# Layer 0 of a four-layer decoder stack: the attention of four batches as a pipeline with two PSUM rings

### What does this kernel compute?

```python
def _L0_xattn_ref(decoder_input, encoder_output, W_q, W_k, W_v, W_o, b_o):
    Q = (decoder_input @ W_q).reshape(B, Sd, HEADS, HEAD_DIM)
    K = (encoder_output @ W_k).reshape(B, Se, HEADS, HEAD_DIM)
    V = (encoder_output @ W_v).reshape(B, Se, HEADS, HEAD_DIM)
    scores = jnp.einsum('bqhd,bkhd->bhqk', Q, K) / jnp.sqrt(jnp.float32(HEAD_DIM))
    attn = jax.nn.softmax(scores, axis=-1)
    out = jnp.einsum('bhqk,bkhd->bqhd', attn, V).reshape(B, Sd, E)
    return out @ W_o + b_o
...
x = x + jnp.tanh(g_xattn[0]) * _L0_xattn_ref(_layernorm(x, axis=-1), ctx_1024, ...)
x = x + jnp.tanh(g_ffn[0]) * _L0_ffn_ref(_layernorm(x, axis=-1), ...)      # one mixed 128x128 matrix
x = x + jnp.tanh(g_xattn[1]) * _L1_xattn_ref(ctx_1024, _layernorm(x, axis=-1))   # distances, then a DTW recurrence
```

### What was edited?

Raw scores of batch b+1 are issued between the shifted scores of batch b. Banks 0 to 2 form a ring that projections, raw scores, turned maxima and the norm's transposes of layer 0 take in a fixed order; banks 3 to 5 form a ring for the shifted scores; banks 6 and 7 take the rest. Both kinds of scores go in eight steps of two banks, maxima and exponentials in pieces of one bank (512 columns). `qk` exists twice. GpSimd's splitting of the context into `c3` and one copy into `Dun` come after the norms of batch 1, where they came before those of batch 0. Distances are issued by batch and by bank, three banks of batches 0 and 1 and of batch 2 inside the last batch. The layer norms of layer 0, the mixing of `weff` and `binarised` change place on VectorE. The core of the diff (lines that only move a bank number, and many removed lines, are left out):

```diff
+RING = ["ln"] + [f"p{j}" for j in range(NJ)] + [f"r{u}" for u in range(10)] + ["t0"] + [f"r{u}" for u in range(10, 16)] + ["t1"]
+def ring(b, item):
+    return b * len(RING) + RING.index(item)
+def unit(u):
+    return u // 8, u // 4 % 2, u % 4
...
+            qks = [qk, early("qk2", [P, NJ, 2, S])]
...
             for b in range(B):
                 inv_std(1, b)
                 inv_std(2, b)
+                if b == 1:
+                    pool.wait_ge(s["ld_cx"], 32)
+                    halves = (cx[:].rearrange("p (b t) d -> p b t d", t=T)[:, :, 0, :], cxr[:])
...
+                    pool.tensor_copy(c3[:, 2], crem).then_inc(s["c3_s"], 1)
+                    pool.wait_ge(s["c3_s"], 1)
+                    pool.wait_ge(s["ld_lane"], 112)
+                    pool.tensor_copy(Dun[:, LAGMAX:LAGMAX + H, 0], lane0[:, 0:1].broadcast_to([P, H])).then_inc(s["padded"], 1)
...
+            def bank(b, item):
+                g = ring(b, item)
+                if g >= 3:
+                    pb, pk = divmod(g - 3, len(RING))
+                    kind, n = RING[pk][0], RING[pk][1:]
+                    if kind == "l":
+                        pe.wait_ge(s["ln_yT"], nth_T(0, pb))
+                    elif kind == "p":
+                        pe.wait_ge(s["q0_s"], NJ * pb + int(n) + 1)
+                    elif kind == "r":
+                        pe.wait_ge(s["s_m"], 16 * pb + int(n) + 1)
+                    else:
+                        pe.wait_ge(s["qm_s"], 2 * pb + int(n) + 1)
+                return g % 3
...
-            def raw_scores(n):
-                (jp, t), half = divmod(n // 2, T), n % 2
+            def raw_scores(b, n):
+                if n % 4 == 0:
+                    pe.wait_ge(s["q0_s"], NJ * b + 2 * (n // 4) + 2)
+                at = [bank(b, f"r{u}") for u in (2 * n, 2 * n + 1)]
                 for jj in range(2):
-                    for i in range(2 * half, 2 * half + 2):
+                    for d in range(2):
+                        jp, t, i = unit(2 * n + d)
                         r = slice(32 * i, 32 * (i + 1))
-                        j = 2 * jp + jj
-                        mm = pe.matmul(PS[:, 2 * (n % 2) + i % 2, jj * S:(jj + 1) * S],
-                                       qk[r, j, 0, t * P:(t + 1) * P], qk[r, j, 1, :], start=True, stop=True)
+                        mm = pe.matmul(PS[:, at[d], jj * S:(jj + 1) * S], qks[b % 2][r, 2 * jp + jj, 0, t * P:(t + 1) * P],
+                                       qks[b % 2][r, 2 * jp + jj, 1, :], start=True, stop=True)
                 mm.then_inc(s["s_p"], 1)
...
-            def shifted_scores(b, u):
-                jp, t = divmod(u, T)
-                at_ = 4 * (1 - u % 2)
+            def shifted_scores(b, n):
+                g = 16 * b + 2 * n
+                if n % 4 == 0:
+                    pe.wait_ge(s["qm_s"], 2 * b + n // 4 + 1)
+                if g >= 2:
+                    pe.wait_ge(s["st_e"], g - 1)
                 for jj in range(2):
-                    if u == 0 and jj:
-                        turn_maxima(b, 1, 0)
-                    j = 2 * jp + jj
-                    for i in range(NI):
+                    for d in range(2):
+                        jp, t, i = unit(2 * n + d)
                         r8 = slice(32 * i, 32 * i + 2 * NJ)
-                        pe.matmul(PS[:, at_ + i, jj * S:(jj + 1) * S], sel[r8, j, :], mT[r8, jp, :],
+                        pe.matmul(PS[:, 3 + (g + d) % 3, jj * S:(jj + 1) * S], sel[r8, 2 * jp + jj, :], mT[r8, jp, :],
                                   start=True, stop=False)
-                    for i in range(NI):
+                    for d in range(2):
+                        jp, t, i = unit(2 * n + d)
                         r = slice(32 * i, 32 * (i + 1))
-                        mm = pe.matmul(PS[:, at_ + i, jj * S:(jj + 1) * S], qk[r, j, 1, t * P:(t + 1) * P],
-                                       qk[r, j, 0, :], start=False, stop=True)
+                        mm = pe.matmul(PS[:, 3 + (g + d) % 3, jj * S:(jj + 1) * S],
+                                       qks[b % 2][r, 2 * jp + jj, 1, t * P:(t + 1) * P],
+                                       qks[b % 2][r, 2 * jp + jj, 0, :], start=False, stop=True)
                 mm.then_inc(s["st_p"], 1)
...
             def weigh(b, jp):
+                pe.wait_ge(s["st_e"], 16 * b + 8 * (jp + 1))
+                if jp:
+                    pe.wait_ge(s["uT_s"], 2 * b + 1)
+                else:
+                    pe.wait_ge(s["v_s"], b + 1)
...
+            pe.wait_ge(s["cst_v"], 1)
+            pe.wait_ge(s["ld_w0"], 112)
+            pe.wait_ge(s["cxT_s"], 3)
+            normed(0)
+            for j in range(NJ):
+                project(0, j)
             norms()
+            for n in range(5):
+                raw_scores(0, n)
+            turn_maxima(0, 0)
+            for n in range(5, 8):
+                raw_scores(0, n)
             for b in range(B):
...
+                n = b + 1
+                value(b)
+                shifted_scores(b, 0)
+                turn_maxima(b, 1)
+                if n < B:
+                    normed(n)
+                shifted_scores(b, 1)
+                if n < B:
+                    project(n, 0)
+                shifted_scores(b, 2)
+                if n < B:
+                    project(n, 1)
                 if b:
                     ln_T(1, b - 1)
...
+                shifted_scores(b, 3)
+                if n < B:
+                    project(n, 2)
+                    project(n, 3)
                 if b:
                     adapt(b - 1)
+                shifted_scores(b, 4)
+                if n < B:
+                    raw_scores(n, 0)
                 else:
+                    distances(0, 0, 1)
+                shifted_scores(b, 5)
+                weigh(b, 0)
+                if n < B:
+                    raw_scores(n, 1)
+                else:
+                    distances(0, 2)
+                shifted_scores(b, 6)
+                if b:
+                    ln_T(2, b - 1)
+                if n < B:
+                    raw_scores(n, 2)
+                else:
+                    distances(1, 0)
+                shifted_scores(b, 7)
+                if n < B:
+                    raw_scores(n, 3)
+                else:
+                    distances(1, 1, 2)
+                if b == 0:
                     pe.wait_ge(s["weff_s"], 1)
...
+                    pe.transpose(PS[:, 7, 0:P], weff[:], ident[:]).then_inc(s["weffT_p"], 1)
                 weigh(b, 1)
...
+                if n < B:
+                    raw_scores(n, 4)
+                    turn_maxima(n, 0)
                 else:
...
+                    distances(2, 0)
+                back(b)
+                if n < B:
+                    raw_scores(n, 5)
+                else:
+                    distances(2, 1)
+                turn(b)
+                if n < B:
+                    raw_scores(n, 6)
+                else:
+                    distances(2, 2)
+                finish(b)
+                if n < B:
+                    raw_scores(n, 7)
+            for b in range(B - 1):
+                lane_norms(b)
+                distances(b, 3)
             ln_T(1, B - 1)
             adapt(B - 1)
...
             ln_T(2, B - 1)
...
+            lane_norms(B - 1)
+            distances(B - 1, 0, 1, 2, 3)
...
+            def weights(b, n):
+                act.wait_ge(s["st_p"], 8 * b + n + 1)
+                for u in (2 * n, 2 * n + 1):
+                    jp, t, i = unit(u)
+                    act.activation(pT[:, t, 2 * NI * jp + i:2 * NI * (jp + 1):NI, :],
+                                   PS[:, 3 + (16 * b + u) % 3, :].rearrange("p (j q) -> p j q", j=2),
+                                   ACT.Exp, scale=HD ** -0.5).then_inc(s["st_e"], 1)
...
+            for j in range(NJ):
+                projected(0, j)
             act.wait_ge(s["aa_p"], 1)
             copy(aab[:], PS[:, 6, 0:H]).then_inc(s["aa_s"], 1)
+            turned_maxima(0, 0)
             for b in range(B):
...
+                n = b + 1
+                values(b)
+                weights(b, 0)
+                turned_maxima(b, 1)
+                if n < B:
+                    ln_yT(0, n)
+                weights(b, 1)
+                if n < B:
+                    projected(n, 0)
+                weights(b, 2)
+                if n < B:
+                    projected(n, 1)
                 if b:
                     ln_yT(1, b - 1)
...
+                weights(b, 3)
+                if n < B:
+                    projected(n, 2)
+                    projected(n, 3)
+                weights(b, 4)
+                weights(b, 5)
+                turned(b, 0)
+                weights(b, 6)
                 if b:
                     columns(b - 1)
+                weights(b, 7)
+                if b == 0:
+                    act.wait_ge(s["weffT_p"], 1)
```

(149 more changed lines are left out.)

140 lines of the change are left out of this document (29 added, 111 removed).

### What does the profiler show before the change?

The page is one execution under the profiler, slowest core; times in us unless marked ns, Lnnn a source line. Parts: engine busy times, 40 slices in busy tenths (PEclk is TensorE's granted clock), DMA queues, the critical chain, the costliest instruction groups (busy, mean ns, idle before and its releaser), DMA issues.

```text
span 563.7 us, 7098 instructions
## 1 busy us (share of the span) xinstructions
PE 342.0 (61%) x2385; PEld 264.9 (47%) x2385; DVE 397.6 (71%) x1546; ACT 149.4 (27%) x293; POOL 45.6 (8%) x67
## 2 busy tenths in 40 slices
PE   2764878797885200000230169999999984488596
PEld 2543546464474100000220159989898962155474
DVE  2687827778226499999469764678999799968620
ACT  2251263441514200000020035355554511022021
POOL 2046000000000000000000002500000000010100
PEclk9956859576797555555585569999999997559895
DMA  5150000000090420000220000000000000000000
GB/s 126 38 157 0 1 1 2 0 2 1 6 292 2 160 55 1 1 1 0 85 38 5 0 0 2 1 2 0 2 1 1 1 2 0 1 0 1 10 10 19
DMA packets 14405, 14.47 MB, mean 26 GB/s; under 512 B 2522, under 2 KB 11040, under 8 KB 14112
## 3 DMA queue, kind: packets, MB, share of 16 engines
q1 hardware_dynamic: 13656, 13.74, 8.3%
q10 hardware_dynamic: 712, 0.27, 0.3%
HBM read 10.60 MB, written 2.81 MB: 24 GB/s over the span
## 4 chain that ended last, share of the span: by engine, by line
PE 45%; DVE 28%; issue 19%; ACT 4%; DMA 2%; POOL 1%; ACTq 0%; SPq 0%; DVEq 0%; POOLq 0%
PE PS L782 10%; PE PS L794 9%; DVE Z L1248 4%; ACT big L1020 3%; PE PS L844 2%; PE PS L555 2%; DVE y L1197 2%; PE PS L876 2%; PE PS L887 2%; PE PS L621 2%; DVE acc L1684 2%; PE PS L484 2%; DVE weff L1352 1%; DVE junk L1482 1%; DVE x L1203 1%
## 5 line engine op out<-in xcount | busy, mean ns | idle before, releaser
L1132 ACT ACTIVATE Z<-PS,b1c 128x256 f32<-128x256 f32 x128 | 53.6, 470 | 50.8 <-PE PS L782 49.9
L782 PE MATMUL PS<-yT,big 128*128 128x256 f32 x256 | 62.2, 387 | 1.9 <-ACT yT L952 1.9
L794 PE MATMUL PS<-big,Z 128*128 128x128 f32 x512 | 62.6, 276 | 0.0
L794 PEld LDWEIGHTS PS<-big,Z 128*128 128x128 f32 x512 | 61.2, 192 | 1.6
L712 PE MATMUL PS<-identb,Dun 128*128 128x128 bf16 x16 | 1.9, 313 | 91.6 <-issue 91.6
L782 PEld LDWEIGHTS PS<-yT,big 128*128 128x128 f32 x256 | 47.1, 194 | 8.3 <-ACT yT L952 3.0
L712 PEld LDWEIGHTS PS<-identb,Dun 128*128 128x128 bf16 x16 | 1.7, 166 | 91.9 <-issue 91.9
L1203 DVE SCALAR_TENSOR_TENSOR x<-PS,gate,x 128x256 f32<-128x256 f32 x20 | 9.6, 481 | 45.7 <-PE PS L587 23.7
L1248 DVE TENSOR_REDUCE Z<-PS 128x4 f32<-128x1024 f32 x32 | 37.9, 1218 | 5.1 <-PE PS L521 4.8
L952 ACT ACTIVATE Z<-PS 128x512 fp32r<-128x512 f32 (+3 forms) x36 | 18.5, 525 | 72.1 <-PE PS L528 39.7
L431 POOL TENSOR_TENSOR rstd<-veps,halfc 128x2 f32<-128x2 f32 x16 | 11.2, 699 | 323.3 <-DVE veps L1189 323.3
(11 more groups left out here) (284 smaller groups left out, 754.8 us busy)
## 6 DMA issues: line engine op xcount, KB each, us to landing
big<-in_L_ffn_W SPq DMA_DIRECT2D x1, 2048.0 KB
dD<-Dun SPq DMA_DIRECT2D x1, 1071.0 KB, 6.8
Dw<-dD SPq DMA_DIRECT2D x1, 1071.0 KB
dC<-Cw SPq DMA_DIRECT2D x1, 632.0 KB, 2.9
dD<-Dun SPq DMA_DIRECT2D x1, 527.0 KB, 2.7
x<-in_x SPq DMA_DIRECT2D x1, 512.0 KB, 4.1
cx<-in_ctx SPq DMA_DIRECT2D x1, 512.0 KB, 5.4
ads<-in_L_ffn_W SPq DMA_DIRECT2D x8, 64.0 KB
```

What stands on the lines that cost most here:

```text
L782: mm = pe.matmul(PS[:, 2 + 2 * (n % 2) + c // 2, (c % 2) * S:(c % 2 + 1) * S], w1[:, e, c * P:(c + 1) * P], yT[:, b, :], start=True, stop= ...
L794: mm = pe.matmul(PS[:, 6 + n % 2, t * D:(t + 1) * D], hT[:, CH * (n % 2) + c, t * P:(t + 1) * P], w2[:, e, c, :], start=(c == 0), stop=(c ...
L1132: last = act.activation(hT[:, CH * (n % 2) + c, :], PS[:, 2 + 2 * (n % 2) + c // 2, (c % 2) * S:(c % 2 + 1) * S], ACT.Relu, bias=b1c[:, e ...
```

### What were the times without the change?

| what | value |
|---|---|
| time, median of 3 | 567.06 us |
| profiled execution: its own time, its span | 565.48 us, 563.7 us |
| PE busy over the span | 342.0 us (61%) |
| DVE, ACT, POOL busy over the span | 397.6, 149.4, 45.6 us |
| granted clock of TensorE, mean | 0.747 |
| chain that ended last | PE 45%, DVE 28%, issue 19%, ACT 4% |
| layer 0 up to the last distance operation on the chain | 181.8 us |

### What was predicted before the run?

TensorE was taken as the nearest bound, idle or slow beside VectorE and ScalarE. Savings of 12 us from three batches, 5 us from the first, and some 5 less 2 from distances sum to 20 us: 547 us, range 533 to 560.

### Faster or slower?

The edit cost 2.0% of the run time.

The kernel after the change takes 577.72 us (median of 4 runs, 576.05 to 581.85) against 566.71 us for the kernel before in the same sessions: a ratio of 1.0204, 95% interval 1.0145 to 1.0263. It is slower, by 1.5 to 2.6%. The profiled execution took 577.48 us, its span is 575.7 us, 12.0 us more than before.

What follows compares the result with a forecast made beforehand.

Steps and rivals of the forecast that it cites:

- a PE load of 26 to 30 us: Layer 0, one batch: estimated TensorE busy time after the change, against 28.3 us of 33.3 before.
- a period near 29 us: Layer 0, batch to batch: overlapping TensorE with maxima and exponentials cuts 33.3 us, saving 4 us in each of three batches.
- the halved row groups: Layer 0 shifted scores: two row groups at a time, not four, put at 2 to 3 us more PE.
- 0.84 and 0.54: Granted TensorE clock read between 80 and 120 us of the kernel before; no term for a change in it.
- Batch 0 was to lose 5 us less to VectorE beside GpSimd: First batch of layer 0: norm and weff steps lose less time on VectorE beside GpSimd, 5 us net.
- GpSimd's work came back a batch later: Layer 0: GpSimd's splitting of the context moves a batch later and takes back part of the first batch's gain.
- The maxima and exponentials in halves: Layer 0: pieces of 512 columns pay their fixed part more often, estimated 1 us and 2.5 us a batch.
- The distances: End of layer 0: first batches' distances run inside the last batch, some 5 us saved, less 2 for the part left over.
- The way to the other side: Layer 0: VectorE's three-bank ring holds up TensorE each half step; period 33 us, added work remains, 572 us; slower given 0.06.

### Why was the prediction wrong?

The prediction was 547 us, in 533 to 560, from a saving of 20 us. Measured were 577.72 us, 11 us more than before.

**The main cause.** TensorE became the engine that everything waits for, and the change raised its time: between two batches it was busy 34.0 us of a period of 37.5 us, against 27.3 of 33.3 before, and ScalarE stood 24.2 us over layer 0 before its exponentials, waiting for TensorE, where it had stood 1.5 us. Two things raised it. The shifted scores run on two groups of 32 rows in place of four: sixteen products took four starts 0.21 us apart, now eight do. And the same projections and weighings ran at a lower granted clock, 0.64 in the period for 0.71. With the selection products (the 8-row products that subtract the maximum) left out of the changed kernel, which brings the shifted scores back to as many starts as before, TensorE was busy 25.5 us, the period was 30.4 us, and the kernel took 561.08 us in place of 577.72: 16.6 us less and 1.3% under the kernel before. The same edit in the kernel before gave 0.4% (566.17 against 567.78 us); there TensorE's time fell by 1.7 us and not 8.5, and the steps stood beside exponentials of 1.88 us. How the 16.6 us divide between fewer starts and the higher clock is not shown, and that four row groups inside the pipeline would give the same was not tried.

**The step that failed** is the estimate of TensorE's load: "a PE load of 26 to 30 us" and so "a period near 29 us", 4 us saved in each of three batches. It failed twice. By the prediction's own terms, 28.3 us busy and 2 to 3 us more for the halved row groups, the load was 30.3 to 31.3 us, above its own range, and left 2 to 3 us to be saved at best. And the clock was put at nothing: TensorE's busy time was carried over as if it stayed the same at any place. Measured were 34.0 us. This table is for one batch; an entry is the time in which a record of the step ran, each instant counted once:

| TensorE time in one batch, us | before | after | without selection products | projections in one group |
|---|---|---|---|---|
| shifted scores | 5.3 | 8.1 | 5.1 | 8.2 |
| projections | 3.7 | 7.9 | 6.1 | 5.7 |
| weighing | 5.6 | 7.2 | 5.6 | 5.6 |
| TensorE busy, period | 27.3, 33.3 | 34.0, 37.5 | 25.5, 30.4 | 28.7, 34.4 |
| granted clock | 0.71 | 0.64 | 0.78 | 0.75 |

The halved row groups added 2.8 us, as estimated; the projections added 4.2 us and the weighing 1.6 us with not one product more. At the half clock throughout, the eight steps would have cost 4.6 us more than the four: 16 starts of 0.21 us, and four times the 0.3 us by which a step (1.15 us) is longer than its four starts. That the pipeline itself gains is seen where TensorE has less to do: without the selection products, with 25.5 us of load, its period between these two batches was 30.4 us, near the 29 that were forecast, and the kernel before without the same products had 33.1 us with a load of 25.6.

**The clock.** The prediction read 0.84 and 0.54 and made no term of it. It depends on what runs when. Before, the projections came behind the weighing, and from 86 to 90 us, while most of them ran, the granted clock was 1.00. After, they stand between steps of 8-row and 32-row products, and from 68.46 to 83.40 us the clock is 0.50 although TensorE never rests. The Trainium skill, "TensorE: Matmul & The Clock Gate", in its section "Loop structure matters more than you think", says that matmuls issued back to back keep the clock up. The traces differ: in these 14.94 us back to back was not enough. That the place of the projections matters is shown by putting them in one group: 5.7 us of TensorE and not 7.9, and two periods shorter by 2.7 and 3.1 us. But the kernel took 577.29 us, the time of the changed one, since the next period was 1.7 us longer and the last stretch 1.8 us. So the clock is shown as a large part of TensorE's longer time, and the gain of that order as one that did not last.

**What held, in part.** Batch 0 was to lose 5 us less to VectorE beside GpSimd. The weff steps fell from 7.8 to 2.5 us. The period of batch 0 fell by 4.9 us, but by the forecast it should have fallen by the pipeline's 4 us too, and the pipeline made the next period 4.2 us longer; so that 4.9 is near 5 is partly luck, and no run took the two apart. GpSimd's work came back a batch later as foreseen: at 129.7 to 134.7 us of the changed kernel's chain, the norm takes 1.70 us and the squares 3.23 us (1636 ns each, and 288 ns in the batch before), and this period is 39.4 us where the one before it is 37.5. The maxima and exponentials in halves cost 41.2 against 37.9 us and 34.7 against 28.7 us in all, 0.8 us a batch where 1 was estimated and 1.5 where it was 2.5; neither engine was the limit.

**The distances** were to save 3 us by running inside the last batch. The last batch to the end of the distances took 8.0 us more instead. In it the four long exponentials spanned 7.2 us before, the eight pairs 22.6 us after, and what lies behind fell from 34.0 to 26.7 us. Three quarters of the distances of batches 0 to 2 now stand inside the batch and take some 10 us of the chain; all of them took 7.0 us behind it before, where batches 0 and 2 ran side by side. The first of them ran slowest:

```profile
157.51 3.52 PE PS L621 x128
...
162.94 3.51 PE PS L621 x64
```
```profile
157.23 3.56 PE PS L677 x32
...
165.50 0.95 PE PS L677 x16
```

The first two lines are of the chain before, 128 products in 3.52 us and 64 in 3.51; the last two are of the chain after, 32 in 3.56 us and 16 in 0.95. With the distances put back behind the batch the stretch was 50.6 us and not 49.2, in runs that scatter too much for a verdict. Without the selection products it was 45.9 us, so a part of the 8.0 us is the main cause again. The rest stays open.

**The way to the other side** that the prediction named was VectorE holding up TensorE at each half step through the ring of three banks, with a period that stays at 33 us. TensorE did wait for maxima, 2.5, 0.9 and 2.8 us in the three periods, but this is not what made the time: VectorE waited 20.7 us for raw scores over the whole of layer 0, and with less work for TensorE the period fell by 7.1 us. The time that the prediction gave for this way, 572 us, was nearer than the forecast, for another reason.

### What carries over to other kernels?

A pipeline pays back only what the fullest engine has free. Before overlapping two stages, count the fullest engine's work in the new form: in starts and not in instructions, since a step that fills two row groups takes as many starts as one that fills four, and at the clock of their new neighbours, since the same projections took 3.7 us in one order and 7.9 in the other. Then check that the sum fits into the period that is forecast. And work that was hidden behind another engine has a price again once that engine is no longer the one waited for: leaving out the same products was worth 0.4% in one order and 2.9% in the other.

### What did the runs show of the hardware?

- Products on different groups of 32 rows were not held to program order. In the kernel before, with its shifted scores issued as eight products for row groups 0 and 1 and then eight for 2 and 3, they started in fours 0.21 us apart, the second pair 0.03 us behind the first. The Trainium skill, "TensorE: Matmul & The Clock Gate", section "Part 3: Packing small matmuls — row/col tiling", says that matmuls start and end strictly in program order; this trace differs.
- Changing between products of 128 rows and of 32 cost time. At the half clock the first two projection products behind a step take 1.15 us in the chain and 0.85 us behind other projections, and a step of four starts, which at 0.21 us make 0.85 us, takes 1.15 us. The Trainium skill, "TensorEngine Tiling (Array Packing)", section "Key Properties", says that a change of tiling mode drains TensorE; the trace agrees, at some 0.3 us.
- TensorE busy for 14.94 us without a gap had half its clock the whole time, with 32 of its 60 products on 8 or 32 rows.
- The seven weff steps took 1112 ns each on average while GpSimd was copying and subtracting (43.6 to 51.6 us of the kernel before), and 352 ns each in the kernel after (51.7 to 54.4 us), where GpSimd has no recorded work after 43.6 us until the next norm.
